# Packed attention operands ordered by key part, and query heads packed through a DRAM scratch on SP's queue

## The chip, the core and the metric
The kernel runs on one core of a Trainium2 chip. The metric is device time in microseconds (us) of one execution; the times given are medians over several executions.

## The reference
The model is two layers, each a cross attention and an expert stage, over 2 batches of 256 tokens of width 128. The context has 2 x 512 tokens. The change touches the attention of the second layer:

```python
def _L1_xattn_ref(Q, K, V, W_Q, b_Q, W_K, b_K, W_V, b_V, W_O, b_O):   # 16 heads of width 8
    q = _split_heads(Q @ W_Q + b_Q)
    k = _split_heads(K @ W_K + b_K)
    v = _split_heads(V @ W_V + b_V)
    scores = jnp.einsum('bhqd,bhkd->bhqk', q, k) * inv_sqrt_dk
    weights = jax.nn.softmax(scores, axis=-1)
    out = jnp.einsum('bhqk,bhkd->bhqd', weights, v)
...
x = x + jnp.tanh(g_xattn[0]) * _L0_xattn_ref(_layernorm(x), ctx_1024, ...)
x = x + jnp.tanh(g_ffn[0]) * _L0_ffn_ref(_layernorm(x), ...)
x = x + jnp.tanh(g_xattn[1]) * _L1_xattn_ref(_layernorm(x), ctx_1024, ctx_1024, ...)
x = x + jnp.tanh(g_ffn[1]) * _L1_ffn_ref(_layernorm(x), ...)
```

## The kernel before, in words
The five engines have programs of their own, written out by hand, and wait for each other on semaphores. The order of the instructions in a program is the order in which its engine runs them; nothing is moved by a planner. DMAs are issued by SP (most), by ACT (two constants and `gateup`) and by POOL.

**Precision by parts.** The scores of the second attention are computed on PE in bf16. So that they come out as in f32, keys and queries are each split into three bf16 parts (high, middle, low), and all nine products of a query part and a key part are summed. With a head width of 8 that is 72 rows, and the nine products of one head become one matmul with 72 contraction rows. `TERMS` is the list of the nine pairs (query part i, key part j); its n-th pair fills the rows 8n to 8n+7 of both packed operands, `kpack` and `qpack`. Before, i is the outer loop. `qpack` lies in the memory of `fc1T_sb` (so it can be filled only once the experts' first product is done, and the trace calls it `fc1T_sb`), `q3` in that of `va0` (`va` in the trace), `q1` in that of `ctxT_sb`. Partitions are the rows; a row of `kpack` holds 16 heads x 1024 keys (32 KB), a row of one batch of `qpack` 16 heads x 256 queries (8 KB).

**Keys.** The parts `k3` (128 partitions, which are 16 heads x 8) are written by SP to a scratch in DRAM, eight transfers, one for each d (L340), so that a row is (part, d) with all heads and keys behind one another. SP waits for them and issues three fills (L343). Fill i takes all 24 scratch rows, key parts 0 to 2, into the 24 rows of `kpack` that belong to query part i. PE waits for `kpack_in` just before the first score (L797).

**Queries of batch 0.** VectorE splits them (L1330 to L1337) and PE packs them: for a head, three matmuls (one for each part) with a 0/1 matrix `selq_bf` that picks the 8 rows of that head and copies them to the rows of the terms (`pack_part`, L717). `selq_bf` serves heads 0 to 7; `selq_up` is the same matrix with its halves exchanged, for heads 8 to 15. Heads 0 to 3 are packed ahead of the loop (`pack_head` copies them on ACT, L1070), the pairs 2 to 7 of heads between the score matmuls of the first six steps (`pack_q`, L722, and `pack` on ACT, L1074).

**Queries of batch 1.** ACT adds the bias (L1109), POOL splits them (L452 to L455), writes the parts to the scratch `q_rows` in eight transfers, one for each d (L457), computes the residual bias (L387, L391), waits for the writes, and loads the packed rows in nine transfers, one for each term (L462).

**The score loop** (L798) runs over units s of four heads j: units 0 to 3 are batch 0, units 4 to 7 batch 1. For each head PE computes the raw scores of two query tiles, `raw_scores(s, j, qt)` (72 x 512 matmuls), VectorE takes each row's maximum (L1380), and a unit's maxima go back as rows of `qpack` (`max_rows`, L1104). Seven steps later PE computes the shifted scores of the head transposed (`scores`), ACT takes the exponential (L1096), and eleven steps later PE multiplies by the values (`weighted`, operand `arena,va`). The raw scores go round a ring of three PSUM banks, so PE is at most three row maxima ahead of VectorE. At step (4, 0) PE waits for the loads of batch 1 (L803). Behind the loop come the projection, a layernorm and the last expert stage; SP loads `down` for it once the loop's last product is done (L346) and stores the result. ACT issues the two loads of `gateup` after the products of the first expert stage (L1061).

Of the kernel before, what the change touches and what calls it, by code (L numbers as in the profile page):

```python
# [25 lines left out]
P = 128  # L26
D = 128
NB = 2
SQ = 256
# [30 lines left out]

TERMS = [(i, j) for i in range(3) for j in range(3)]
NROW = len(TERMS) * DH
# [45 lines left out]
def build(nc, x, small, consts, selq, onerows, gates, rows, ctxT, w0, w1, fc1T, fc2, b2, shGU, shD, gateup, down, kscr, qscr, out):  # L108
    with ExitStack() as ctx:
# [7 lines left out]
        krows = kscr.rearrange("p k s -> (p k) s").rearrange("(j d h) s -> j d h s", j=3, d=DH)  # L117
        qrows = nc.dram_tensor("q_rows", (3, DH, H, SQ), BF16).ap()

# [48 lines left out]
        selq_bf = sb("selq_bf", [P, 3, HPE, NROW], BF16)  # L168
        selq_up = sb("selq_up", [P, 3, HPE, NROW], BF16)
        iota_bf = sb("iota_bf", [P, CAP0], BF16)  # L170
# [12 lines left out]
        def late_view(at, n, pattern, dt=F32, **k):  # L183
# [97 lines left out]

        L = {n: sem("load_" + n) for n in ("x", "small", "const", "const_b", "gates", "rows", "ctx", "selq", "selq_up", "w0", "ctx_b", "w1", "fc1", "fc2",
                                           "b2", "sh", "gu", "down")}

        S = {n: sem(n) for n in (
            "half_set", "vchain", "gchain", "tanh_done", "consts_bf", "bvcol_set", "k0_ps", "v0_ps", "k0_sb",
            "va0_sb", "bias0_ps", "bias0_sb", "xb0", "xb1", "nT0_ps", "nT0_sb", "q0_ps", "q0_sb", "sc0_ps",
            "shift0", "probs0_sb", "p0T_ps", "p0T_sb", "pv0_ps", "att0", "attT0_ps", "attT0_sb", "o0_ps", "nT1_ps",
# [4 lines left out]
            "kpack_in", "nT2_ps", "nT2_sb", "q1_ps", "q1_sb", "q3_sb", "ring_full",  # L293
            "ring_free", "minus_max_set", "mrow_ps", "mrow_sb", "kpack_zero", "qpack_zero", "qp_ps", "qpack_sb", "scr_out", "scr_out_b",
            "qpack1_in", "s1_ps", "probs1_sb", "pv1_ps", "outT1_sb", "attT1_ps", "attT1_sb", "o1_ps", "nT3_ps",
# [9 lines left out]
        FIRSTB = [6, 2, 3, 4]  # L305
        PACKB = [None, None, 2, 3, 4, 5, 2, 3]
        TAILT, TAILO = 7, (6, 7)
# [9 lines left out]
        @block.sync  # L317
        def _(sp):
            sp.dma_start(x_sb[:], x).then_inc(L["x"], 16)
            sp.dma_start(ctxT_sb[:, 0:SK], ctxT[:, 0:SK]).then_inc(L["ctx"], 16)  # L320
            sp.dma_start(ctxT_sb[:, SK:], ctxT[:, SK:]).then_inc(L["ctx_b"], 16)
            sp.dma_start(const_sb[:, K_RANK:], consts[:, K_RANK:]).then_inc(L["const_b"], 16)
            sp.dma_start(w1_sb[:], w1).then_inc(L["w1"], 16)
            sp.dma_start(selq_bf[:], selq).then_inc(L["selq"], 16)
            for half in range(2):
                sp.dma_start(selq_up[half * HPE * DH:(half + 1) * HPE * DH, :, :, :],
                             selq[(1 - half) * HPE * DH:(2 - half) * HPE * DH, :, :, :]).then_inc(L["selq_up"], 16)
            sp.dma_start(fc1T_sb[:], fc1T).then_inc(L["fc1"], 16)
            sp.dma_start(fc2_sb[:], fc2).then_inc(L["fc2"], 16)
            sp.dma_start(shGU_sb[:], shGU).then_inc(L["sh"], 16)  # L330
            sp.dma_start(shD_sb[:], shD).then_inc(L["sh"], 16)
            sp.wait_ge(S["kpack_zero"], 1)
            for j in range(GH):
                sp.dma_start(kpack[MROW + j:KROWS:GH, j::GH, :], onerows[:, j::GH, :]).then_inc(S["kpack_in"], 16)

            sp.wait_ge(S["k3_sb"], 1)
            for d in range(DH):
                sp.dma_start(krows[:, d, :, :].rearrange("j h s -> h j s"), k3[d:P:DH, :, :]).then_inc(S["scr_out"], 16)  # L340
            sp.wait_ge(S["scr_out"], 16 * DH)
            for i in range(3):
                sp.dma_start(kpack[3 * i * DH:3 * (i + 1) * DH, :, :], krows.rearrange("j d h s -> (j d) h s"))\  # L343
                    .then_inc(S["kpack_in"], 16)

            sp.wait_ge(S["pv1_ps"], UNITS)  # L346
            sp.dma_start(down_sb, down).then_inc(L["down"], 16)
            for i in range(NT):
                sp.wait_ge(S["res3"], i + 1)
                sp.dma_start(out[:, i, :], res[3][:, i, :]).then_inc(S["stored"], 16)  # L350
            sp.wait_ge(S["stored"], 16 * NT)
# [3 lines left out]
        def _(pool):  # L355
# [27 lines left out]
            def residual_bias(l, src):  # L383

                pool.wait_ge(S["tanh_done"], 1)
                pool.wait_ge(S[f"bias{l}_sb"], 1)
                link(pool.tensor_scalar(gbias[:, l, :], bias[:, l, :], tanhg[:, l:l + 1], None, ALU.mult))  # L387
                if l:
                    pool.wait_ge(RES, (1 + 1) * NT)
                for i in range(NT):  # L390
                    pool.tensor_tensor(xb_sb[:, i, :], src[:, i, :], gbias[:, l, :], ALU.add).then_inc(S[f"xb{l}"], 1)  # L391

# [58 lines left out]
            pool.wait_ge(S["q1_sb"], NT)  # L451
            link(pool.tensor_copy(q3[:, 0, t], q1[:, t]))  # L452
            link(pool.tensor_tensor(q1r[:, t], q1[:, t], q3[:, 0, t], ALU.subtract))
            link(pool.tensor_copy(q3[:, 1, t], q1r[:, t]))
            link(pool.tensor_tensor(q3[:, 2, t], q1r[:, t], q3[:, 1, t], ALU.subtract))  # L455
            for d in range(DH):
                pool.dma_start(qrows[:, d, :, :].rearrange("i h t -> h i t"), q3[d:P:DH, :, SQ:]).then_inc(S["scr_out_b"], 16)  # L457
            residual_bias(1, res[1])
            pool.wait_ge(S["scr_out_b"], 16 * DH)
            pool.wait_ge(S["qpack_zero"], 1)  # L460
            for n, (i, j) in enumerate(TERMS):
                pool.dma_start(qpack[n * DH:(n + 1) * DH, 1, :, :], qrows[i, :, :, :]).then_inc(S["qpack1_in"], 16)  # L462
            for i in (0, 2):
# [17 lines left out]
        def _(pe):  # L481
# [219 lines left out]
            pe.wait_ge(L["selq"], 16)  # L701
            pe.wait_ge(L["selq_up"], 32)
            ring = [0]
# [13 lines left out]
            def pack_part(h, part, at_bank, col):  # L717
                pick = selq_bf if h < HPE else selq_up
                return mm(bank[0:NROW, at_bank, col:col + SQ], pick[:, part, h % HPE, :], q3[:, part, 0:SQ],
                          start=part == 0, stop=part == 2)  # L720

            def pack_q(pair):  # L722

                if PACKB[pair] == 5:
                    pe.wait_ge(S["q1_sb"], NT)
                elif pair - 4 >= 2:
                    pe.wait_ge(S["qpack_sb"], 2 * (pair - 4) + 2)
                else:
                    pe.wait_ge(S["qpack_sb"], FIRSTB.index(PACKB[pair]) + 1)
                for h in (2 * pair, 2 * pair + 1):  # L730
                    for part in range(3):
                        ins = pack_part(h, part, PACKB[pair], (h % 2) * SQ)
                ins.then_inc(S["qp_ps"], 2)
# [18 lines left out]
            def scores(u, j):  # L752
# [4 lines left out]
                if n >= 2:  # L757
                    pe.wait_ge(S["probs1_sb"], n - 1)
                else:
                    pe.wait_ge(S["qpack_sb"], H)  # L760
                if j == 0:
# [36 lines left out]
            for s in range(UNITS + 5):  # L798
                for j in range(GH):
                    if s < NG:  # L800
                        pe.wait_ge(S["qpack_sb"], s * GH + j + 1)
                    elif (s, j) == (NG, 0):
                        pe.wait_ge(S["qpack1_in"], 16 * len(TERMS))  # L803
                    if s < UNITS:
# [13 lines left out]
                    if (s, j) == (0, 1):  # L818
                        pe.wait_ge(S["nT2_sb"], NT)
                        mm(bank[:, 5, 0:SQ], w1_sb[:, 0, :], normedT[2][:, 2:4, :].rearrange("p i t -> p (i t)"))\  # L820
                            .then_inc(S["q1_ps"], 2)
                    if 2 + s * GH + j < H // 2:
                        pack_q(2 + s * GH + j)
# [169 lines left out]
        def _(act):  # L993
# [88 lines left out]
            for s in range(UNITS + 5):  # L1082
                for j in range(GH):
# [23 lines left out]
                    if (s, j) == (0, 1):  # L1107
                        act.wait_ge(S["q1_ps"], NT)
                        act.activation(q1[:, SQ:], bank[:, 5, 0:SQ], ACT.Identity, bias=vec(V_BQ1)).then_inc(S["q1_sb"], 2)  # L1109
                    if 2 + s * GH + j < H // 2:  # L1110
                        pack(2 + s * GH + j)
# [52 lines left out]
        def _(dve):  # L1164
# [62 lines left out]
            for i in range(NT):  # L1227
                dve.wait_ge(S["o0_ps"], i + 1)
                dve.wait_ge(S["xb0"], i + 1)
                dve.scalar_tensor_tensor(out=res[0][:, i, :], in0=bank[:, 4 + i, 0:D], scalar=tanhg[:, 0:1],  # L1230
                                         in1=xb_sb[:, i, :], op0=ALU.mult, op1=ALU.add).then_inc(RES, 1)
                dve.wait_ge(RES, 0 * NT + i + 1)
                ln_stats(1, i, res[0][:, i, :])
# [107 lines left out]
            def residual3(i):  # L1341

                dve.wait_ge(S["o1_ps"], max(i + 1, 2))
                dve.wait_ge(S["xb1"], i + 1)
                o = bank[:, 1, (2 + i) * P:(3 + i) * P] if i < 2 else bank[:, TAILO[i - 2], 0:D]
# [224 lines left out]
```

## Time and profile before

| | |
|---|---|
| three timed runs, median | 179.2 us |
| lowest and highest | 177.21 and 182.09 us |
| span of the profiled execution, first to last instruction | 177.0 us |
| PE busy | 154.0 us, 87% |
| VectorE (DVE) busy | 107.0 us, 60% |
| ACT busy | 85.1 us, 48% |
| POOL busy | 64.1 us, 36% |
| mean granted TensorE clock | 0.981 of 2.4 GHz |
| DMA | 15.42 MB in 4294 packets |

The profile gives no other time for the profiled execution than its span. Busy shares are of the span; matmul ends are modelled, so a busy PE isn't PE at its peak. PEld is the loading of matmul weights, which overlaps PE. An idle time that stands behind an instruction as `[1.03 <-DMA ...]` is what its engine waited just before it, and what ended the wait. Of the chain that ended last, 62% of the span is PE, 15% DVE, 9% POOL, 5% DMA.

### The profile page before, as it was taken

The page shows a single profiled execution, that of the slowest core. Times are in us where ns is not written, and L with a number is a line of the kernel's source. Part 1 is how long each engine was busy: PE and PEld are TensorE (multiplying, and loading weights), DVE is VectorE, ACT ScalarE, POOL GpSimd, SP SyncE. Part 2 cuts the span into 40 slices and gives each one's busy share as a digit, 9 for nine tenths or more (in the row PEclk, how much of TensorE's full clock was granted, in tenths as well). Part 3 has the DMA queues.
Part 4 walks back from the last instruction along what each step waited for, and adds up shares of the span by engine and source line. Part 5 has one row for each costly group of instructions (what it writes and reads, how often), then busy time and mean ns, then how long its engine had stood idle before and what let it go on. Part 6 is the DMA issues. An engine that isn't in the chain of part 4 may idle for free.

```text
span 177.0 us, 3316 instructions
## 1 busy us (share of the span) xinstructions
PE 154.0 (87%) x1241; PEld 104.8 (59%) x1246; DVE 107.0 (60%) x296; ACT 85.1 (48%) x144; POOL 64.1 (36%) x95
## 2 busy tenths in 40 slices
PE   0499996699999988998997999998986888999994
PEld 0255892673589985763443445444543664599994
DVE  0549848798734367799987889885331568402032
ACT  2124536362046204757975877878961066601110
POOL 6479934786493712199900000000020446000000
PEclk9999999659999999999999999999999999999999
DMA  5999920005587692001440000000004200000002
GB/s 148 390 327 426 400 85 2 0 2 133 134 178 152 135 341 122 0 20 28 74 61 4 0 0 4 0 0 4 0 0 122 119 2 2 0 4 0 4 1 62
DMA packets 4294, 15.42 MB, mean 87 GB/s; under 512 B 949, under 2 KB 1845, under 8 KB 3493
## 3 DMA queue, kind: packets, MB, share of 16 engines
q1 hardware_dynamic: 2980, 11.66, 21.3%
q10 hardware_dynamic: 576, 2.44, 3.9%
q0 software_dynamic: 720, 1.09, 3.0%
q8 instruction: 11, 0.18, 0.5%
q14 instruction: 7, 0.05, 0.1%
HBM read 13.94 MB, written 1.25 MB: 86 GB/s over the span
## 4 chain that ended last, share of the span: by engine, by line
PE 62%; DVE 15%; POOL 9%; DMA 5%; issue 4%; ACT 3%; POOLq 0%; ACTq 0%; DVEq 0%
PE bank L483 55%; PE bank L487 5%; DMA fc1T_sb<-q_rows 3%; POOL fc1T_sb L462 2%; POOL q_rows L457 2%; DVE top L1262 2%; DVE k L1264 2%; DMA x_sb<-in_x 2%; DVE stats L1174 2%; POOL rstd L372 1%; ACT arena L1132 1%; POOL xb L391 1%; DVE normed L1179 1%; DVE meanvar L1175 1%; DVE res_b L1230 1%
## 5 line engine op out<-in xcount | busy, mean ns | idle before, releaser
L1380 DVE TENSOR_REDUCE mx<-bank 128x1 f32<-128x512 f32 x64 | 41.9, 687 | 6.5 <-PE bank L483 6.1
L1096 ACT ACTIVATE arena<-bank 128x1024 f32<-128x1024 f32 x32 | 32.1, 1025 | 9.5 <-PE bank L483 8.9
L368 POOL TENSOR_SCALAR rstd<-meanvar 128x2 f32<-128x2 f32 x10 | 2.2, 223 | 62.0 <-DVE meanvar L1175 62.0
L483 PE MATMUL bank<-kpack,fc1T_sb 72*128 72x512 bf16 x64 | 22.7, 383 | 1.7 <-DMA fc1T_sb<-q_rows 1.0
L483 PE MATMUL bank<-fc1T_sb,kpack 104*128 104x256 bf16 x128 | 19.3, 272 | 0.1
L483 PE MATMUL bank<-arena,va 128*32 128x256 f32 x256 | 18.6, 387 | 0.5 <-ACT outT L1090 0.5
L483 PEld LDWEIGHTS bank<-fc1T_sb,kpack 104*128 104x128 bf16 x128 | 12.0, 97 | 6.2 <-issue 1.6
L483 PEld LDWEIGHTS bank<-kpack,fc1T_sb 72*128 72x128 bf16 x64 | 6.1, 97 | 12.2 <-issue 5.4
L487 PE MATMUL bank<-const_sb,normed 128*128 128x128 f32 x16 | 4.3, 339 | 8.9 <-DVE normed L1179 8.9
L483 PEld LDWEIGHTS bank<-arena,va 128*32 128x32 f32 x256 | 6.2, 108 | 6.8 <-issue 4.3
L487 PEld LDWEIGHTS bank<-const_sb,normed 128*128 128x128 f32 x16 | 2.3, 156 | 12.9 <-issue 7.4
L483 PE MATMUL bank<-selq_bf,zeros_bf 128*128 128x512 bf16 (+1 forms) x37 | 8.8, 370 | 0.5 <-issue 0.3
L483 PE MATMUL bank<-kpack,arena 128*128 128x128 f32 (+1 forms) x72 | 8.6, 278 | 0.0
L1104 ACT CAST fc1T_sb<-bank 8x1024 bf16<-8x1024 f32 x8 | 8.0, 1005 | 0.8 <-PE bank L483 0.6
L483 PEld LDWEIGHTS bank<-kpack,arena 128*128 128x128 f32 x72 | 8.2, 192 | 0.3 <-issue 0.2
L483 PE MATMUL bank<-normedT,shGU_sb 128*128 128x256 f32 (+1 forms) x28 | 7.8, 419 | 0.5 <-DVE starts_int L1440 0.5
L372 POOL TENSOR_TENSOR rstd<-rstd,minus_half 128x2 f32<-128x2 f32 x10 | 7.1, 714 | 1.5
L483 PE MATMUL bank<-kpack,fc_sb 128*128 x64 | 7.4, 276 | 0.2 <-issue 0.2
L483 PEld LDWEIGHTS bank<-kpack,fc_sb 128*128 128x128 f32 x64 | 7.2, 192 | 0.6 <-issue 0.6
L483 PE MATMUL bank<-arena,fc1T_sb 128*128 128x64 f32 x64 | 7.3, 275 | 0.0
L483 PEld LDWEIGHTS bank<-arena,fc1T_sb 128*128 128x128 f32 x64 | 7.2, 192 | 0.0
L483 PE MATMUL bank<-arena 128*128 128x128 f32 (+1 forms) x44 | 6.6, 306 | 0.6 <-DVE arena L1313 0.5
(231 smaller groups left out, 298.9 us busy)
## 6 DMA issues: line engine op xcount, KB each, us to landing
kpack<-k_parts SPq DMA_DIRECT2D x3, 768.0 KB
fc1T_sb<-in_fc1T SPq DMA_DIRECT2D x1, 2048.0 KB, 12.2
fc_sb<-in_fc SPq DMA_DIRECT2D x1, 2048.0 KB, 16.4
fc_sb<-in_gateup ACTq DMA_DIRECT2D x2, 1024.0 KB, 7.3
arena<-in_down SPq DMA_DIRECT2D x1, 1024.0 KB, 4.7
k_parts<-arena SPq DMA_DIRECT2D x8, 96.0 KB, 2.2
fc1T_sb<-q_rows POOLq DMA_DIRECT2D x9, 64.0 KB, 3.0
ctxT_sb<-in_ctxT SPq DMA_DIRECT2D x2, 256.0 KB, 5.0
```

Of the source, the lines that this page charges most:

```text
L368: pool.tensor_scalar(rstd[:, k, i:i + 2].unsqueeze(2), meanvar[:, k, i:i + 2, 1:2], EPS, None, ALU.add)\
L372: pool.tensor_tensor(rstd[:, k, i:i + 2], rstd[:, k, i:i + 2], minus_half[:, i:i + 2], ALU.pow)\
L457: pool.dma_start(qrows[:, d, :, :].rearrange("i h t -> h i t"), q3[d:P:DH, :, SQ:]).then_inc(S["scr_out_b"], 16)
L462: pool.dma_start(qpack[n * DH:(n + 1) * DH, 1, :, :], qrows[i, :, :, :]).then_inc(S["qpack1_in"], 16)
L483: return pe.matmul(o, lhsT, rhs, start=start, stop=stop, **k)
L487: return pe.transpose(o, src, ident[0:n, 0:n])
L1096: act.activation(probs1[:, n % (2 * GH), :, :], bank[:, 2 + 2 * (n % 2):4 + 2 * (n % 2), :], ACT.Exp, scale=SCALE)\
L1104: act.copy(qpack[MROW:KROWS, b, g * GH:(g + 1) * GH, :], bank[MROW:KROWS, r, 0:SQ].unsqueeze(1).to_broadcast([2 * GH, GH, SQ]))\
L1174: link(dve.bn_stats(stats[:, k, i, :], src))
L1262: link(dve.max(top[0:HE, 8 * r:8 * (r + 1)], src))
L1264: link(dve.match_replace(work[:, r % 2, :], top[0:HE, 8 * r:8 * (r + 1)], src, -1.0))
L1380: dve.tensor_reduce(mx1[:, b * 2 + qt, g * GH + j:g * GH + j + 1], bank[:, r, :], AX_X, ALU.max)\
```

## The change
The list of terms is turned: the key part j is now the outer loop, so rows 24j to 24j+23 of both operands belong to key part j, with the query parts 0 to 2 in them. Then:
- fill i of `kpack` puts key part i, eight scratch rows, three times behind one another (a source read with a repeated outermost dimension of 3);
- the three query parts form 24 rows in the order of the scratch, so they are loaded as one transfer, three times in all, into the row groups 0, 24 and 48;
- the scratch of the queries is written in three transfers, one for each query part as soon as that part is split, on SP's queue, and there is one scratch for each batch;
- of batch 0, PE packs heads 0 to 7 only; heads 8 to 15 (`HELD` on) come through the scratch and are awaited at step (2, 0). `selq_up`, its two loads and the last four pairs' packing and copies are gone;
- POOL only splits batch 1, with a semaphore step for each part; all of its query DMAs go;
- two semaphores of the residual become one, counted on.

`PE` waits at the first two shifted scores also for the second batch's queries (`q1_sb`), as they use PSUM bank 5.

```diff
-TERMS = [(i, j) for i in range(3) for j in range(3)]
+TERMS = [(i, j) for j in range(3) for i in range(3)]
+HELD = 8
...
-        qrows = nc.dram_tensor("q_rows", (3, DH, H, SQ), BF16).ap()
+        qrows = [nc.dram_tensor(f"q_rows{b}", (3, DH, H - HELD * (1 - b), SQ), BF16).ap() for b in range(NB)]
...
-        PACKB = [None, None, 2, 3, 4, 5, 2, 3]
+        PACKB = [None, None, 2, 3]
...
             sp.dma_start(selq_bf[:], selq).then_inc(L["selq"], 16)
-            for half in range(2):
-                sp.dma_start(selq_up[half * HPE * DH:(half + 1) * HPE * DH, :, :, :],
-                             selq[(1 - half) * HPE * DH:(2 - half) * HPE * DH, :, :, :]).then_inc(L["selq_up"], 16)
...
             sp.wait_ge(S["scr_out"], 16 * DH)
             for i in range(3):
-                sp.dma_start(kpack[3 * i * DH:3 * (i + 1) * DH, :, :], krows.rearrange("j d h s -> (j d) h s"))\
-                    .then_inc(S["kpack_in"], 16)
+                sp.dma_start(kpack[3 * i * DH:3 * (i + 1) * DH, :, :],
+                             krows[i].unsqueeze(0).to_broadcast([3, DH, H, NB * SK])).then_inc(S["kpack_in"], 16)
+
+            held = slice(HELD * DH, P)
+            for i in range(3):
+                sp.wait_ge(S["q3_sb"], i + 1)
+                sp.dma_start(qrows[0][i].rearrange("d h t -> h d t"), q3[held, i, 0:SQ]).then_inc(S["scr_q"], 16)
+            sp.wait_ge(S["scr_q"], 16 * 3)
+            sp.wait_ge(S["qpack_zero"], 1)
+            for j in range(3):
+                sp.dma_start(qpack[3 * j * DH:3 * (j + 1) * DH, 0, HELD:H, :], qrows[0].rearrange("i d h t -> (i d) h t"))\
+                    .then_inc(S["qpack0_in"], 16)
+            for i in range(3):
+                sp.wait_ge(S["q3_late"], i + 1)
+                sp.dma_start(qrows[1][i].rearrange("d h t -> h d t"), q3[:, i, SQ:T]).then_inc(S["scr_q"], 16)
+            sp.wait_ge(S["scr_q"], 32 * 3)
+            for j in range(3):
+                sp.dma_start(qpack[3 * j * DH:3 * (j + 1) * DH, 1, :, :], qrows[1].rearrange("i d h t -> (i d) h t"))\
+                    .then_inc(S["qpack1_in"], 16)
...
             pool.wait_ge(S["q1_sb"], NT)
-            link(pool.tensor_copy(q3[:, 0, t], q1[:, t]))
+            pool.tensor_copy(q3[:, 0, t], q1[:, t]).then_inc(S["q3_late"], 1)
+            pool.wait_ge(S["q3_late"], 1)
             link(pool.tensor_tensor(q1r[:, t], q1[:, t], q3[:, 0, t], ALU.subtract))
-            link(pool.tensor_copy(q3[:, 1, t], q1r[:, t]))
-            link(pool.tensor_tensor(q3[:, 2, t], q1r[:, t], q3[:, 1, t], ALU.subtract))
-            for d in range(DH):
-                pool.dma_start(qrows[:, d, :, :].rearrange("i h t -> h i t"), q3[d:P:DH, :, SQ:]).then_inc(S["scr_out_b"], 16)
+            pool.tensor_copy(q3[:, 1, t], q1r[:, t]).then_inc(S["q3_late"], 1)
+            pool.wait_ge(S["q3_late"], 2)
+            pool.tensor_tensor(q3[:, 2, t], q1r[:, t], q3[:, 1, t], ALU.subtract).then_inc(S["q3_late"], 1)
             residual_bias(1, res[1])
-            pool.wait_ge(S["scr_out_b"], 16 * DH)
-            pool.wait_ge(S["qpack_zero"], 1)
-            for n, (i, j) in enumerate(TERMS):
-                pool.dma_start(qpack[n * DH:(n + 1) * DH, 1, :, :], qrows[i, :, :, :]).then_inc(S["qpack1_in"], 16)
...
                 for j in range(GH):
-                    if s < NG:
+                    if s * GH < HELD:
                         pe.wait_ge(S["qpack_sb"], s * GH + j + 1)
+                    elif (s * GH, j) == (HELD, 0):
+                        pe.wait_ge(S["qpack0_in"], 16 * 3)
                     elif (s, j) == (NG, 0):
-                        pe.wait_ge(S["qpack1_in"], 16 * len(TERMS))
+                        pe.wait_ge(S["qpack1_in"], 16 * 3)
...
-                    if 2 + s * GH + j < H // 2:
+                    if 2 + s * GH + j < HELD // 2:
                         pack_q(2 + s * GH + j)
```

## Rows read from the trace of the kernel before
**Rows 1.** The page: the span, and PE's busy tenths in 40 slices.
```profile
span 177.0 us, 3316 instructions
...
PE   0499996699999988998997999998986888999994
```
**Rows 2.** The chain of waits that ended last: start us, us, what.
```profile
87.72 6.06 DMA fc1T_sb<-q_rows
93.82 3.23 PE bank L483 x30
...
97.48 6.29 PE bank L483 x58
...
137.23 0.36 DVE res_b L1346
```
**Rows 3.** Waits of PE and of SP: waiter, ended by, total us, times, longest us.
```profile
PE bank L483 <- DMA fc1T_sb<-q_rows: 1.0, 1, 1.0
...
SPq L343 <- DMA k_parts<-arena: 1.6, 1, 1.6
```
**Rows 4.** Stretches: length, busy us (instructions) by engine, granted clock, DMA share, GB/s.
```profile
28.80:32.40 3.60, 2.24 (x13) 1.46 (x12) 3.11 (x15) 2.71 (x8) 1.67 (x5) 0.98 0.01 2
...
34.00:39.00 5.00, 4.89 (x22) 4.50 (x22) 4.33 (x14) 2.65 (x11) 4.48 (x3) 0.50 0.00 2
...
46.00:60.60 14.60, 14.43 (x155) 12.24 (x155) 7.40 (x15) 5.86 (x9) 8.16 (x12) 1.00 0.77 163
...
64.00:67.00 3.00, 2.95 (x24) 2.42 (x23) 2.40 (x11) 0.00 (x0) 0.94 (x2) 1.00 1.01 412
...
71.46:81.38 9.92, 9.34 (x62) 6.31 (x62) 9.01 (x17) 6.09 (x13) 6.39 (x13) 1.00 0.07 18
81.38:92.80 11.42, 10.45 (x85) 5.07 (x84) 10.95 (x21) 10.17 (x12) 6.76 (x14) 1.00 0.35 56
...
86.00:92.00 6.00, 6.00 (x60) 2.75 (x58) 5.71 (x11) 5.00 (x6) 2.22 (x5) 1.00 0.54 77
```
**Rows 5.** DMA issues: ns min/median/max, first and last start; landing; a load's KB and landing.
```profile
L343 SPq DMA_DIRECT2D kpack<-k_parts x3: 344/350/366, 46.0 to 46.8; - x3
...
L340 SPq DMA_DIRECT2D k_parts<-arena x8: 587/594/614, 39.3 to 43.8; - x8
...
L326 SPq DMA_DIRECT2D selq_up<-in_selq x2: 580/632/683, 3.5 to 4.2; - x2
...
L462 POOL DMA_DIRECT2D fc1T_sb<-q_rows x9: 502/508/610, 83.6 to 87.7; - x9
...
DMA to landing us min/median/max: 2.1/3.0/6.1
...
fc_sb<-in_gateup ACTq DMA_DIRECT2D x2, 1024.0 KB, 7.3
```
**Rows 6.** DMA view of 44 to 64 us, 40 slices of 0.5 us.
```profile
GB/s 131 152 188 8 0 393 197 66 131 66 393 197 131 0 66 328 197 197 0 33 328 197 262 0 0 328 197 262 0 0 344 262 197 0 16 115 147 229 328 426
```
**Rows 7.** Timeline of 64 to 82 us: start, us, engine, line, operation, [idle before].
```profile
68.61 0.48 DVE L1330 TENSOR_SCALAR va<-bank,small_sb 128x256 bf16<-128x256 f32 x1 [0.46 <-PE bank L483]
...
69.72 0.29 DVE L1335 CAST va<-ctxT_sb 128x256 bf16<-128x256 f32 x1
...
70.04 0.43 DVE L1337 TENSOR_TENSOR va<-ctxT_sb,va 128x256 bf16<-128x256 f32 x1
...
71.46 0.59 PE L483 MATMUL bank<-kpack,fc1T_sb 72*128 72x512 bf16 x2 [0.22 <-ACT fc1T_sb L1070]
...
72.11 0.82 PE L483 MATMUL bank<-va,selq_bf 128*72 128x256 bf16 x6
...
73.89 0.47 ACT L1109 ACTIVATE ctxT_sb<-bank,small_sb 128x256 f32<-128x256 f32 x1 [0.29 <-PE bank L483]
...
74.43 0.40 POOL L452 CAST va<-ctxT_sb 128x256 bf16<-128x256 f32 x1 [5.10 <-ACT ctxT_sb L1109]
...
76.12 0.67 POOL L455 TENSOR_TENSOR va<-ctxT_sb,va 128x256 bf16<-128x256 f32 x1
```

More of the change, by code:

```diff
@@ L168, in build @@
         selq_bf = sb("selq_bf", [P, 3, HPE, NROW], BF16)
-        selq_up = sb("selq_up", [P, 3, HPE, NROW], BF16)
         iota_bf = sb("iota_bf", [P, CAP0], BF16)
@@ L279, in build @@
         iota_places = late_view(6912, PLACES // 2, "p s -> p s", F16)
-        L = {n: sem("load_" + n) for n in ("x", "small", "const", "const_b", "gates", "rows", "ctx", "selq", "selq_up", "w0", "ctx_b", "w1", "fc1", "fc2",
+        L = {n: sem("load_" + n) for n in ("x", "small", "const", "const_b", "gates", "rows", "ctx", "selq", "w0", "ctx_b", "w1", "fc1", "fc2",
                                            "b2", "sh", "gu", "down")}
@@ L286, in build @@
             "half_set", "vchain", "gchain", "tanh_done", "consts_bf", "bvcol_set", "k0_ps", "v0_ps", "k0_sb",
-            "va0_sb", "bias0_ps", "bias0_sb", "xb0", "xb1", "nT0_ps", "nT0_sb", "q0_ps", "q0_sb", "sc0_ps",
+            "va0_sb", "bias0_ps", "bias0_sb", "xb", "nT0_ps", "nT0_sb", "q0_ps", "q0_sb", "sc0_ps",
             "shift0", "probs0_sb", "p0T_ps", "p0T_sb", "pv0_ps", "att0", "attT0_ps", "attT0_sb", "o0_ps", "nT1_ps",
@@ L293, in build @@
             "kpack_in", "nT2_ps", "nT2_sb", "q1_ps", "q1_sb", "q3_sb", "ring_full",
-            "ring_free", "minus_max_set", "mrow_ps", "mrow_sb", "kpack_zero", "qpack_zero", "qp_ps", "qpack_sb", "scr_out", "scr_out_b",
+            "ring_free", "minus_max_set", "mrow_ps", "mrow_sb", "kpack_zero", "qpack_zero", "qp_ps", "qpack_sb", "scr_out", "scr_q", "q3_late", "qpack0_in",
             "qpack1_in", "s1_ps", "probs1_sb", "pv1_ps", "outT1_sb", "attT1_ps", "attT1_sb", "o1_ps", "nT3_ps",
@@ L390, in residual_bias @@
                 for i in range(NT):
-                    pool.tensor_tensor(xb_sb[:, i, :], src[:, i, :], gbias[:, l, :], ALU.add).then_inc(S[f"xb{l}"], 1)
+                    pool.tensor_tensor(xb_sb[:, i, :], src[:, i, :], gbias[:, l, :], ALU.add).then_inc(S["xb"], 1)
             for i in (0, 2):
@@ L701, in _ @@
             pe.wait_ge(L["selq"], 16)
-            pe.wait_ge(L["selq_up"], 32)
             ring = [0]
@@ L717, in pack_part @@
             def pack_part(h, part, at_bank, col):
-                pick = selq_bf if h < HPE else selq_up
-                return mm(bank[0:NROW, at_bank, col:col + SQ], pick[:, part, h % HPE, :], q3[:, part, 0:SQ],
+                return mm(bank[0:NROW, at_bank, col:col + SQ], selq_bf[:, part, h, :], q3[:, part, 0:SQ],
                           start=part == 0, stop=part == 2)
             def pack_q(pair):
[L724 to L729, printed above, removed]
+                pe.wait_ge(S["qpack_sb"], FIRSTB.index(PACKB[pair]) + 1)
                 for h in (2 * pair, 2 * pair + 1):
@@ L759, in scores @@
                 else:
-                    pe.wait_ge(S["qpack_sb"], H)
+                    pe.wait_ge(S["qpack_sb"], HELD)
+                    pe.wait_ge(S["q1_sb"], NT)
                 if j == 0:
@@ L1109, in _ @@
                         act.activation(q1[:, SQ:], bank[:, 5, 0:SQ], ACT.Identity, bias=vec(V_BQ1)).then_inc(S["q1_sb"], 2)
-                    if 2 + s * GH + j < H // 2:
+                    if 2 + s * GH + j < HELD // 2:
                         pack(2 + s * GH + j)
@@ L1228, in _ @@
                 dve.wait_ge(S["o0_ps"], i + 1)
-                dve.wait_ge(S["xb0"], i + 1)
+                dve.wait_ge(S["xb"], i + 1)
                 dve.scalar_tensor_tensor(out=res[0][:, i, :], in0=bank[:, 4 + i, 0:D], scalar=tanhg[:, 0:1],
@@ L1343, in residual3 @@
                 dve.wait_ge(S["o1_ps"], max(i + 1, 2))
-                dve.wait_ge(S["xb1"], i + 1)
+                dve.wait_ge(S["xb"], NT + i + 1)
                 o = bank[:, 1, (2 + i) * P:(3 + i) * P] if i < 2 else bank[:, TAILO[i - 2], 0:D]
```

## Prediction
> **What bounds the kernel now.** The page's span and its 40 slices come first [rows 1]: PE stands at 9 tenths through most of the 177.0 us. The chain of waits says which work carries the end where the change lies [rows 2]. From 71.46 us it is the score loop of the second attention, eight units of four heads. In the chain there is one hole that belongs to the change: the nine loads of the second batch's packed queries are issued until 87.7, land at 93.8, and only then does the loop go on. The list of waits prices the hole at 1.0 us of idle PE [rows 3]. Behind it the loop runs at 6.7 us a unit on PE, and nothing there is touched. Ahead of it, from 71.46 to 81.38 (the first two units), VectorE's 64 row maxima set the pace: it is busy 9.01 of 9.92 us, and 10.95 of 11.42 in the next two units [rows 4]. So a saving on PE before 92.8 is worth only what VectorE is idle there.
>
> The third thing to read is a transfer that isn't in the chain. The three fills of `kpack` are issued at 46.0 to 46.8 and the score loop waits for them [rows 5]. The DMA view of 44 to 64 us, in slices of 0.5 us, shows how they run [rows 6]: waves of 2.5 us (393, 197, 66, 131 and 0 GB/s add up to 787, times 0.5 us = 393 KB, which is twelve rows of 32 KB). A fill has 24 rows outermost; twelve are in flight at a time. 72 rows are six waves, 15 us at 160 GB/s, over at about 62. PE needs them at 71.4: 9 us of slack, which nothing waits for today.
>
> **The change, part by part.**
>
> Kept out of the sum: the two loads of `selq_up` go (632 ns of issue each [rows 5]); what follows them on SP's queue starts 1.3 us sooner, and its first reader, the expert stage, comes tens of us behind the landing. The merged residual semaphores order the same instructions. POOL keeps its four splitting operations, loses 17 issues of about 0.51 us (8.7 us), and its residual bias is read at 137 us [rows 2].
>
> *Query heads 8 to 15 of batch 0 leave PE.* Four pairs of packing go, 0.65 us of PE each (72.11 to 72.76 [rows 7]), 2.6 us, and four copies on ACT, which isn't late. VectorE sets the pace, idle 0.9 us over the two units, of which 0.4 is the start. I take 0.5 us gained; ends 0 and 2.6.
>
> *Their new path.* The three parts are ready at 69.1, 70.0 and 70.5 (68.61, 69.72 and 70.04 plus durations [rows 7]). Three writes at 0.59 us of SP each end at 71.2; the last landing took 1.6 us in the like place of the keys (SP's wait [rows 3]), so 72.8. Three reads at 0.35 us, 73.9; 24 rows of 4 KB each, 288 KB at the 77 to 160 GB/s of such fills [rows 4, 6], 1.8 to 3.7 us, and 1.2 to be seen: 77 to 79. They are wanted at 81.38. Hidden by 2 to 4 us.
>
> *Batch 1 on SP's queue.* Parts at 74.8, 76.0 and 76.8 (POOL's steps [rows 7]); last write issued 77.4, landed 79.0; reads issued by 80.1; 576 KB in 3.7 to 7.5 us, so 85 to 89 against 92.8. The hole of 1.0 us closes.
>
> *The order of the rows, and so the fills of `kpack`.* The rows are to be ordered by key part, so each fill puts one part into three groups of eight rows: `krows[i].unsqueeze(0).to_broadcast([3, DH, H, ...])`. As many bytes as before, 2.36 MB, as many rows of 32 KB. But the outermost dimension of the source is now 3, where it was 24. The trace shows that the rate goes with that number: 128 outermost rows run at 412 GB/s, 24 at 160, 8 (the old query loads) at 77 [rows 4, 6]. Twelve rows in flight are half of 24; a source with 3 outermost steps can be dealt to 3 lanes. 412 to 426 GB/s over 16 lanes is 26.6 a lane. A 32 KB row then takes 1.23 us at best, and each lane has 24 of them: 29.6 us. Bounds: no loss, if the dealing goes by the destination alone, and 24 times the 2.5 us that a row takes today, 60 us. Today's 2.5 us comes with twelve lanes in 24 neighbouring partitions; with three lanes eight partitions apart the uncrowded 1.23 is the nearer row. On the way the two 1 MB `gateup` loads of ACT's queue [rows 5] use the same lanes (131 KB a lane, 4.9 us): the fills end between 79.3 (the two alternate row by row) and 80.7 (the load goes first). I take 80.0, and 1.2 us to PE's start, the distance between the end of the query flow at 92.6 and 93.82. The score loop starts at 81.2 instead of 71.46: 9.8 us later.
>
> The Trainium skill (DMA: Bandwidth & Descriptors, "Why a DMA increments its semaphore by 16 and not by 1") says that a transfer runs on the largest number of engines up to 16 that divides the outermost dimension of both sides; its "Rules for kernel authors" name a leading broadcast of c copies as held to c engines. By it today's fill has 12 engines, which the waves of twelve bear out, and the new one 3; with the edit costed at nothing, the sum would be 175.5 for the span instead of 186.6. No row here shows a leading dimension of 3.
>
> *What else is late then.* The first writes of queries stand behind the fills on the same lanes and land by about 81.5; SP waits for them, and behind that wait stand the reads (issued to 82.6, in place by 87; wanted at 81.2 + 10 = 91) and the second batch's writes. Those depend on ACT's copy of the second half of the queries, which follows the first score pairs (73.89 is 2.4 behind the start [rows 7]), so 84; POOL's splits end at 86.5, SP's last write 87.1, landed 89, reads issued 90, in place by 95 to 99; wanted at 81.2 + 21 = 102. Both hidden.
>
> *The clock.* PE stands for almost 10 us. After the thin stretch from 28.8 to 34 the granted clock fell to 0.50, 1.2 GHz, and with PE fully busy from 34 it stayed there for 5 us [rows 4]. The first unit's PE work is 4 score pairs at 0.44, 2 pairs of packing at 0.65, 0.2 of transposes and 0.4 of projection: 3.7 us, 7.4 at half clock. Five us of that do 68%, the rest takes 1.2: 6.2 against 4.9 at VectorE's pace, 1.3 lost. Ends 0 and 3 (PE is thinner in the first units without the packing, and the clock could fall again).
>
> **Sum** against the profiled execution: 177.0 + 9.8 - 1.0 - 0.5 + 1.3 = 186.6 us of span. The page gives no time beside the span; the fastest timed run is 177.21, the median 179.2, 2.2 above the span. Forecast for the median: 188.8.
>
> **The rivals.**
>
> *The fills keep their rate.* The dealing goes by the destination's 24 partitions, or in another way that holds the waves. Then the fills end near 62 and only the gains are left: -1.0 and -0.5, with up to +1 if the thinner PE loses clock. Median 177.7, between 176.5 and 179.5. It decides at a rate: 2.36 MB in the 24 us from 46.2 to 70.2 is 98 GB/s; from four lanes up (106, less for `gateup`) nothing is lost. For it: as many bytes and rows, and a destination that is unchanged. Against it: the twelve in flight. 0.18.
>
> *Three lanes, each at today's row time.* 24 x 2.5 = 60 us from 46.2, plus 1.2 and some of `gateup`: start at 108 to 112, +36 to +40 and the rest of the sum: about 216. For it: all three lanes read the same 0.26 MB of scratch at once, and no row shows a lone lane in it. Against it: in waves of 24 neighbouring partitions the lanes crowd each other, three would not. 0.09.
>
> *The scratch becomes the wait at unit 2.* The fills are in time, but heads 8 to 15 are late. The slowest query landing now is 6.1 us [rows 5]; 73.9 + 6.1 = 80.0, still ahead of 81.38. A miss of 1 to 2 us gives 179 to 180. 0.05.
>
> *PE's relief counts in full.* 2.6 to 3.3 us for the four pairs and 1.0 for the hole, if VectorE's idle is really PE's doing: 174.9 to 175.6, just over 2% faster. Against it: VectorE's 95% in these units. 0.05.
>
> **How the numbers follow.** The forecast has what is left, 0.63: between 185 and 194 (lanes 5% off either way 1.5, `gateup` 1, clock 0 to 3, the runs' spread 2). Slower by over 2% (above 182.8; 2% is about what a measurement tells from no change): 0.63 + 0.09 = 0.72. Within 2%: 0.18 + 0.05 = 0.23. Faster: 0.05. The range reaches over the case of kept rate, which holds too much to be left out, and up to lanes a quarter slower than taken (7 us): 177 to 197. Left out are the 0.09, the 0.05 and the edge of 0.18, near 0.17.
>
> **What would show it.** Right: in the DMA view from 46 us on about 80 GB/s until 79 to 80 instead of waves of 160 until 62; a PE wait of 9 to 10 us for `kpack` before the first score; PEclk at 5 behind it; no wait for `q_rows` at units 2 and 4; eight units between 20 and 22 us per four. Wrong: waves of 393 KB as before, or a first score at 71.5; then the first rival holds. A first score behind 100 means the second. A wait for `q_rows` at unit 2 that is the longest of PE's means the third.

## The result, and the profile after
The changed kernel takes 197.46 us (median of 5 runs, 197.06 to 199.31) against 179.2; the ratio is 1.108, 95% interval 1.104 to 1.113. It is slower by 18.3 us. Some executions of every kernel show a lower clock and a time 2% or more above the others: the medians take them in, the ratios with their intervals leave them out, and so do the two times given for the rotated kernel. The forecast of 188.8 had the direction and the place, but half of the size, and the time lies 0.5 us above the range.

The page, span and slices (PE's busy tenths, the granted clock in tenths), beside [rows 1]:

```profile
span 197.5 us, 3251 instructions
...
PE   0799985999999930077899999999898678999995
...
PEclk9999997599999995558555799999999999999999
```
Counted from 1, slices 15 to 17 are a hole in PE. The clock is at 5 in slice 8, as it is about there in the kernel before [rows 4], and twice more: in slices 16 to 18, over the hole and just behind it, and again in 20 to 22, where PE is busy. The chain of waits names the hole (start, us, what):

```profile
47.49 37.76 DMA kpack<-k_parts
85.25 0.05 issue
85.30 1.03 PE bank L493 x2
...
91.13 3.08 DVE mx L1386 x5
...
95.87 21.61 PE bank L493 x119
```
A single piece of 37.8 us, from the issue of the last fill of `kpack` to PE's start; the chain of the kernel before had no fill in it. Beside [rows 3], the longest waits of PE and SP:

```profile
PE bank L493 <- DMA kpack<-k_parts: 14.1, 1, 14.1
...
SPq L350 <- DMA q_rows<-va: 15.9, 1, 15.9
```
PE stands for 14.1 us; the wait for `q_rows` is gone from PE's list, though SP itself stands for 15.9 us behind its first writes of queries: they land only when the fills are over, and its loads go out at 87.2, where the prediction had them by 82.6. The DMA view of 44 to 64 us in slices of 0.5 us, beside [rows 6]:

```profile
GB/s 127 152 176 0 0 0 197 0 33 0 0 197 0 197 0 197 0 0 197 0 147 66 0 131 66 131 66 0 131 66 164 66 131 66 98 328 360 360 459 328
```
Where twelve rows came down in each 2.5 us, three come down in each 1.2 us: 197 GB/s in one slice is 98 KB, three rows of 32 KB, one on each of three lanes (a lane is one of the core's 16 DMA engines; the DMA share of 0.19 at 72 to 85.3 below is three of them). Then the stretches, with the columns of [rows 4]:

```profile
46.80:62.00 15.20, 14.98 (x173) 13.13 (x172) 7.02 (x15) 5.86 (x9) 9.09 (x10) 1.00 0.24 88
62.00:68.00 6.00, 5.50 (x40) 4.48 (x40) 4.08 (x15) 0.54 (x3) 0.94 (x2) 1.00 1.02 283
...
72.00:85.30 13.30, 0.00 (x1) 0.01 (x1) 0.00 (x0) 0.06 (x1) 0.00 (x0) 0.56 0.19 79
85.30:90.60 5.30, 5.30 (x19) 3.74 (x20) 2.58 (x4) 1.43 (x3) 0.22 (x1) 0.50 0.21 65
90.60:94.20 3.60, 2.46 (x9) 0.68 (x7) 3.07 (x6) 0.58 (x1) 3.29 (x7) 0.97 0.18 51
94.20:111.00 16.80, 16.11 (x65) 6.97 (x65) 12.24 (x25) 8.20 (x9) 0.90 (x3) 0.50 0.15 37
111.00:130.00 19.00, 18.97 (x175) 8.81 (x175) 16.31 (x33) 15.73 (x18) 0.00 (x0) 1.00 0.00 1
```
Two losses can be read here. The first score comes at 85.3 instead of 71.46, 13.8 us later. And the clock comes back at 90.6, as foreseen, 5.3 us into the work, but falls again at 94.2 and stays at 0.50 for 17 us. In this profiled run the part from the first score to the end is 112.2 us long (197.5 - 85.3), 6.7 more than before (177.0 - 71.46 = 105.5), though the wait at unit 4 is gone. The profiled run is the longest of the five (199.31 us, with the lowest mean clock, 0.896 against 0.904 to 0.913), so of its 20.5 us over the kernel before, some 2 are not in the median.

### The profile page after: what moved, and what is told of

Same layout as the page of the kernel before. It is cut to its first block, busy times and chain, and to the rows that moved or that the text cites. A ratio compares the mean times of both kernels' runs of the same rounds, so it can differ in the third digit from the quotient of the medians.

```text
span 197.5 us, 3251 instructions
## 1 busy us (share of the span) xinstructions
PE 162.3 (82%) x1222; PEld 106.4 (54%) x1222; DVE 107.5 (54%) x296; ACT 82.8 (42%) x140; POOL 55.4 (28%) x78
## 4 chain that ended last, share of the span: by engine, by line
PE 54%; DMA 22%; DVE 9%; POOL 5%; issue 3%; SPq 3%; ACT 3%; POOLq 0%; ACTq 0%
PE bank L493 50%; DMA kpack<-k_parts 19%; PE bank L497 4%; DVE mx L1386 3%; SPq L337 2%; POOL rstd L386 2%; DMA x_sb<-in_x 1%; DVE stats L1180 1%; DMA k_parts<-arena 1%; POOL arena L432 1%; POOL arena L428 1%; ACT arena L1138 1%; DVE normed L1185 1%; SPq L340 1%; DVE res_b L1236 1%
## 5 line engine op out<-in xcount | busy, mean ns | idle before, releaser
L493 PE MATMUL bank<-kpack,fc1T_sb 72*128 72x512 bf16 x64 | 27.1, 462 | 15.6 <-DMA kpack<-k_parts 14.1
L493 PE MATMUL bank<-fc1T_sb,kpack 104*128 104x256 bf16 x128 | 22.5, 305 | 0.0
L493 PEld LDWEIGHTS bank<-kpack,fc1T_sb 72*128 72x128 bf16 x64 | 6.8, 108 | 27.6 <-DMA kpack<-k_parts 14.4
L493 PE MATMUL bank<-arena,va 128*32 128x256 f32 x256 | 19.5, 403 | 0.5 <-ACT outT L1096 0.5
L493 PEld LDWEIGHTS bank<-fc1T_sb,kpack 104*128 104x128 bf16 x128 | 13.5, 108 | 8.7 <-issue 4.3
L493 PE MATMUL bank<-selq_bf,zeros_bf 128*128 128x512 bf16 (+1 forms) x41 | 10.0, 379 | 0.0
## 6 DMA issues: line engine op xcount, KB each, us to landing
fc_sb<-in_gateup ACTq DMA_DIRECT2D x2, 1024.0 KB, 16.8
```

The lines of the kernel that those rows point to most:

```text
L493: return pe.matmul(o, lhsT, rhs, start=start, stop=stop, **k)
```

## The experiments
**The order alone.** The kernel before, with the turned list and the repeated source of the fills:

```diff
-TERMS = [(i, j) for i in range(3) for j in range(3)]
+TERMS = [(i, j) for j in range(3) for i in range(3)]
...
-                sp.dma_start(kpack[3 * i * DH:3 * (i + 1) * DH, :, :], krows.rearrange("j d h s -> (j d) h s"))\
-                    .then_inc(S["kpack_in"], 16)
+                sp.dma_start(kpack[3 * i * DH:3 * (i + 1) * DH, :, :],
+                             krows[i].unsqueeze(0).to_broadcast([3, DH, H, NB * SK])).then_inc(S["kpack_in"], 16)
```


> The kernel before, with the order of the terms and the three fills of kpack alone taken from the change (outermost source dimension 3). Lanes theory: the fills last from 46 to 84 as in the changed kernel, the first score stands at 85 instead of 71.5, and the time is 192 to 196 us: 13.8 for the late start and 0 to 4 for the clock, which PE's full packing should bring back sooner than in the changed kernel. Rival (the loss sits in the held heads' way through the scratch and SP's queue): 178 to 181 us, first score at 71.5.

Measured: 194.16 us, ratio 1.085 (1.079 to 1.091). PE's wait for the fills, and stretches of the score loop:

```profile
PE bank L483 <- DMA kpack<-k_parts: 13.6, 1, 13.6
```
```profile
84.70:89.00 4.30, 4.26 (x18) 3.06 (x19) 2.35 (x4) 1.09 (x3) 0.00 (x0) 0.59 0.02 10
89.00:94.00 5.00, 4.56 (x34) 3.11 (x33) 4.56 (x10) 2.70 (x6) 4.08 (x8) 1.00 0.03 10
94.00:98.00 4.00, 3.70 (x23) 1.95 (x22) 3.75 (x8) 3.27 (x4) 3.88 (x9) 1.00 0.15 41
```
Two lines of the diff make 15 of the 18 us. The clock comes back at 89 and stays, with all sixteen heads packed on PE. The rival that put the loss into the held heads' path falls.

**The changed kernel with the fills of before.** Rows need not be ordered by query part or by key part. Row group r can pair key part j with query part (j + r) mod 3: all nine pairs are there, a fill is again the plain 24 rows, and a query load is 24 neighbouring rows of a scratch that holds the parts 0, 1, 2, 0, 1 (shown for batch 1; batch 0's lines change alike).

```diff
-TERMS = [(i, j) for j in range(3) for i in range(3)]
+TERMS = [((j + r) % 3, j) for r in range(3) for j in range(3)]
...
-                sp.dma_start(qrows[1][i].rearrange("d h t -> h d t"), q3[:, i, SQ:T]).then_inc(S["scr_q"], 16)
+                for k in range(i, 5, 3):
+                    sp.dma_start(qrows[1][k].rearrange("d h t -> h d t"), q3[:, i, SQ:T]).then_inc(S["scr_q"], 16)
...
-                sp.dma_start(qpack[3 * j * DH:3 * (j + 1) * DH, 1, :, :], qrows[1].rearrange("i d h t -> (i d) h t"))...
+                sp.dma_start(qpack[3 * j * DH:3 * (j + 1) * DH, 1, :, :], qrows[1][j:j + 3].rearrange("i d h t -> (i d) h t"))...
```


> The changed kernel with the fills of before (24 outermost rows of the source): the terms are ordered so that row group r pairs key part j with query part (j + r) mod 3, the query scratch holds parts 0, 1, 2, 0, 1, and each of the three query loads takes 24 rows from it. Lanes theory: fills over at 62, first score at 71.5, no wait for a query load. Clock theory on top of it: PE is thin in units 0 and 1 without the packing, so the clock falls there and the time is 180 to 185 us. Rival (the clock fell only because PE had stood for 14 us): 176.5 to 178.5 us. Rival (scratch path): a wait of some us for q_rows at unit 2.

Measured: 182.02 and 182.19 us, no interval (184.12 is the median over all four runs). The first score is at 71.35 and PE has no wait for `q_rows` or `kpack` left, so the held heads' path is fully hidden. But the kernel is still some 3 us slower than the one before, and its stretches say where:

```profile
71.50:76.50 5.00, 4.25 (x25) 2.63 (x23) 4.48 (x8) 2.52 (x6) 1.95 (x4) 1.00 0.33 92
76.50:81.50 5.00, 3.40 (x12) 1.40 (x13) 4.95 (x10) 1.00 (x1) 2.45 (x6) 0.81 0.21 56
81.50:87.00 5.50, 5.50 (x22) 2.61 (x21) 4.24 (x9) 3.78 (x4) 0.00 (x0) 0.50 0.46 107
87.00:93.00 6.00, 6.00 (x32) 2.46 (x31) 3.63 (x8) 3.37 (x4) 0.00 (x0) 0.50 0.00 1
```
PE never stands for more than 0.7 us, and the clock still falls, at about 80, behind work in which PE is busy 3.40 of 5.00 us.

**The columns given back.** The same kernel with matmuls on zeros in steps 3 to 7 of the loop (the packing that went had stood in steps 2 to 5). `keep_running(3, 5)` is three matmuls of 512 columns into PSUM bank 5, where nothing reads them; a pair's packing has as many columns:

```diff
                     if 2 + s * GH + j < HELD // 2:
                         pack_q(2 + s * GH + j)
+                    if 3 <= s * GH + j < 8:
+                        if s * GH + j == 3:
+                            pe.wait_ge(S["q1_sb"], NT)
+                        keep_running(3, 5)
```


> The kernel with rotated row groups (fills of kpack as before), and three matmuls on zeros of 512 columns in each of the five steps 3 to 7 of the score loop, as many columns as the packing of one pair had. Clock theory: the granted clock stays at full through units 0 to 3, and the time is 176.5 to 178.5 us: 5 to 7 us less than the same kernel without them, and 1 to 1.5 less than the kernel before. Rival (the held heads' path costs the time, not the clock): the matmuls only add work, 184 us or more.

Measured: 178.64 us, ratio 0.996 (0.992 to 1.000).

```profile
76.30:81.50 5.20, 4.52 (x24) 1.86 (x23) 4.97 (x11) 1.00 (x1) 2.67 (x6) 1.00 0.31 85
81.50:87.00 5.50, 4.85 (x32) 2.68 (x30) 5.32 (x11) 4.80 (x5) 0.00 (x0) 1.00 0.30 77
```
Fifteen useless matmuls make the kernel some 4 us shorter (span 176.3 against 180.3 in the profiled runs; 178.5 against 182.1 by the runs that a ratio takes). Work of about the size that the change took from PE gives the clock back. Whether a relieved PE would be worth something at a full clock, no run shows: wherever PE was relieved, the clock fell. With a single matmul in each step instead of three:

> The rotated kernel with one matmul on zeros in each of the steps 3 to 7 in place of three. If a little more PE work in the thin steps is enough, the clock holds and the time is 178 to 179 us as with three. If the clock goes by how full PE is in these steps, it falls again behind them and the time is 181 to 184.

Measured: 182.96 us (all four runs within 0.15), ratio 1.025 (1.022 to 1.028), against 0.996 with three. This kernel too has the wait for `q1_sb` that came in with the fillers, so that wait isn't what helped.

```profile
76.30:81.50 5.20, 4.02 (x15) 1.35 (x16) 5.20 (x11) 1.01 (x1) 2.95 (x6) 0.92 0.40 107
81.50:87.00 5.50, 5.50 (x21) 2.46 (x20) 3.92 (x8) 3.07 (x3) 0.00 (x0) 0.50 0.30 69
```
**The standing, or the thin steps?** In the changed kernel both could cost the clock. First only the standing is filled:

```diff
+            keep_running(60, 5)
             pe.wait_ge(S["kpack_in"], 16 * (3 + GH))
```


> The changed kernel with 60 matmuls on zeros (128x512, bf16, into a bank that nothing reads) ahead of PE's wait for kpack, 13 us of PE work. First score still at 85. If the standing alone costs the clock: 6.7 us less than the changed kernel, 190 to 191 us. If PE's thin first units lose it in any case: the clock is full at 85, falls again near 90 to 95, and the time is 193 to 197. If the clock costs nothing: 197.5 us.

Measured: 196.95 us, ratio 1.097 (1.090 to 1.105). Over the runs that the ratio takes the median is 196.68, 0.8 us less than the changed kernel, whose own runs spread over 2.2 us.

```profile
84.60:89.60 5.00, 4.35 (x25) 2.73 (x25) 4.32 (x7) 2.01 (x4) 1.79 (x4) 1.00 0.29 79
89.60:92.00 2.40, 1.22 (x4) 0.29 (x3) 2.40 (x7) 0.00 (x0) 2.32 (x6) 0.92 0.23 64
92.00:97.00 5.00, 4.71 (x17) 2.21 (x18) 4.36 (x8) 2.23 (x3) 0.30 (x1) 0.50 0.53 118
```
The loop starts at full clock, at 84.6, and loses it at about 92. Then the standing and the steps (the edit of the fifteen matmuls on top):

> The changed kernel with both: 60 matmuls on zeros ahead of PE's wait for kpack, and three in each of the steps 3 to 7 of the score loop. The fills stay on three lanes, so the first score is still at 85. Clock theory: full clock throughout, and the whole of the 6.7 us behind the first score comes back: 190 to 191 us, 13 us of it the late start less 1 for the closed wait at unit 4. Rival: 195 to 197, as with the bridge alone.

Measured: 192.09 us, ratio 1.073 (1.066 to 1.079), 5.4 us less than the changed kernel. The forecast was 190 to 191. The profiled run, at 194.32 the longest of the five, has full clock throughout the loop. Its loop starts at 87.54, when the sixty matmuls are over, and not when the fills are; behind that it takes 105.0 us:

```profile
90.00:95.00 5.00, 3.98 (x20) 1.50 (x19) 4.77 (x10) 1.03 (x2) 4.18 (x9) 1.00 0.14 39
95.00:100.00 5.00, 5.00 (x30) 2.71 (x31) 4.61 (x9) 2.67 (x3) 0.23 (x1) 1.00 0.49 118
```
**The lanes to themselves.** The changed kernel with `gateup` issued by ACT once the fills have landed:

```diff
-            for half in range(2):
-                act.wait_ge(S["fc2_ps"], 2 * (half + 1))
-                act.dma_start(gateup_sb[...], gateup[...]).then_inc(L["gu"], 16)
...
+                    if (s, j) == (1, 0):
+                        act.wait_ge(S["kpack_in"], 16 * (3 + GH))
+                        act.wait_ge(S["fc2_ps"], PR0)
+                        for half in range(2):
+                            act.dma_start(gateup_sb[...], gateup[...]).then_inc(L["gu"], 16)
```


> The changed kernel with the two gateup loads of ACT's queue issued in the score loop, once the fills have landed. The fills have their three lanes to themselves: 24 rows of 1.21 us each, 29.1 us from 46.8, first score at 77 to 78 instead of 85.3. Time 7 to 8 us less, 189.5 to 191. Rival (the fills are slow by themselves, by all lanes reading one stretch of the scratch): first score at 85, 197.5 us.

Measured: 191.47 us, ratio 1.068 (1.061 to 1.075). The first score, and the rate of the fills:

```profile
78.08 1.03 PE L493 MATMUL bank<-kpack,fc1T_sb 72*128 72x512 bf16 x2 [7.10 <-DMA kpack<-k_parts]
```
```profile
46.80:76.50 29.70, 22.99 (x229) 19.38 (x229) 13.19 (x34) 9.05 (x17) 10.99 (x14) 0.99 0.20 83
```
83 GB/s over 29.7 us are three lanes at 27 to 28 GB/s (the mean takes in the end of the scratch's last writes). So the rival, that the fills are slow by themselves, falls, and sharing with `gateup` costs 7.2 us of start (85.30 - 78.08 in the profiled runs; the medians differ by 6.0).

**Eight lanes.** The changed kernel with each fill cut into three plain ones of eight rows:

```diff
-                sp.dma_start(kpack[3 * i * DH:3 * (i + 1) * DH, :, :],
-                             krows[i].unsqueeze(0).to_broadcast([3, DH, H, NB * SK])).then_inc(S["kpack_in"], 16)
+                for r in range(3):
+                    sp.dma_start(kpack[(3 * i + r) * DH:(3 * i + r + 1) * DH, :, :], krows[i]).then_inc(S["kpack_in"], 16)
```


> The changed kernel with each fill cut into three transfers of eight outermost rows (8 rows of 32 KB, source and destination). If the count of lanes alone sets the rate (8 lanes of up to 27 GB/s), the fills are over in 11 to 16 us, the first score stands at 71.5, and the time is that of the rotated kernel, 184 us. If eight lanes crowd each other in eight neighbouring partitions as the query loads of the kernel before did (77 GB/s), the fills take 30 us plus gateup's share, the first score stands at 80 to 85 and the time is 192 to 198 us.

Measured: 199.23 us (198.69 over the runs that the ratio takes), ratio 1.112 (1.101 to 1.122), no better than three lanes. First score, and the fills' rate ahead of `gateup`:

```profile
84.31 1.04 PE L493 MATMUL bank<-kpack,fc1T_sb 72*128 72x512 bf16 x2 [8.91 <-DMA kpack<-k_parts]
```
```profile
47.00:62.00 15.00, 12.62 (x131) 10.89 (x131) 5.98 (x11) 5.86 (x9) 9.09 (x10) 1.00 0.45 62
```
The stretch leaves out the first wave of eight rows; from 46.5 on it is 77 GB/s. So the count of outermost rows isn't all: eight rows in eight neighbouring partitions move no faster than the old query loads, also 77 [rows 4], and no faster than three rows. The lanes are at work meanwhile: a DMA share of 0.45 is seven of 16, at 9 GB/s each, against 26 where three carry 79 GB/s. Why, no run shows.

**What of the change is worth keeping.** The kernel before, with batch 1 alone on SP's queue, in five writes and three plain loads with the rotated groups; POOL's seventeen DMAs go:

> The kernel before, with all 16 heads of batch 0 still packed on PE, rotated row groups (fills as before), and only batch 1 through the scratch on SP's queue (five writes, three loads of 24 rows). The wait of 1.0 us at unit 4 goes and nothing else changes: 178.0 to 178.4 us at a median of 179.2 for the kernel before, a ratio of 0.994. Rival (another wait takes its place, or PE's pace gives it back): ratio 1.000.

Measured: 178.44 us, ratio 0.9956 (0.9905 to 1.0007). The same with the order of the terms and the fills of before, and the repetition on the query side:

```diff
-                sp.dma_start(qpack[3 * j * DH:3 * (j + 1) * DH, 1, :, :], qrows[j:j + 3].rearrange("i d h t -> (i d) h t"))...
+                sp.dma_start(qpack[3 * j * DH:3 * (j + 1) * DH, 1, :, :], qrows[j].unsqueeze(0).to_broadcast([3, DH, H, SQ]))...
```


> Batch 1 alone on SP's queue and all of batch 0 packed on PE, with the repeated outermost dimension of 3 on the query side: terms in the order of before, the fills of kpack as before, three writes, and three query loads whose source is one part, repeated 3 times (8 rows of 8 KB). Lanes theory: each load of 192 KB runs on 3 lanes at 80 GB/s, 576 KB in 7.2 us, from 80 to 88 us, ahead of the 92.8 at which unit 4 wants them: hidden, and the time is that of the kernel with five writes and plain loads, 178.4 us, ratio 0.995. If they land behind 93, a wait for q_rows of some us appears and the ratio is above 1.

Measured: 178.39 us, ratio 0.9946 (0.9906 to 0.9986). It is 0.5% faster than the kernel before, with 1 just outside the interval, and far from the changed kernel. From the version before it (0.9956) and the rotated kernel with fifteen matmuls (0.996) it can't be told apart. Its query loads, in the DMA view of 76 to 96 us, slices of 0.5 us:

```profile
GB/s 0 0 0 0 0 0 6 125 0 120 31 145 0 0 0 49 0 98 49 0 98 82 66 98 82 66 98 82 66 82 66 115 0 0 0 0 0 0 0 0
```
They run from 83.5 to 92, 0.60 MB at a mean of 70 GB/s and 82 in the later half, three lanes' rate. In this run the first score stands at 74.87, 3.4 us later than in the profile of before, so the loads, wanted there at 92.8, are wanted here at about 96: they are some 4 us early, and PE's wait of 1.0 us is gone.

## Why the prediction was right and wrong
- **The fills on three lanes: right.** 29.6 us were said for the lanes alone. Without `gateup`, 83 GB/s and a first score at 78.08 say the same. The rule of the Trainium skill that the prediction cited ("DMA: Bandwidth & Descriptors", "Rules for kernel authors": a leading broadcast of c copies keeps a DMA to at most c engines) holds here: three rows a wave where there had been twelve.
- **`gateup`'s share: too small, a first term that failed.** I took 4.2 us (fills over at 80.0) by adding up bytes, and a first score at 81.2. It came at 85.3. Alone with their lanes the fills let PE start at 78.08, so the sharing costs 7.2 us, 3.0 more than I took and more than the 4.9 that `gateup`'s bytes fill. Why sharing costs more than the bytes stays open; the two loads of `gateup` suffer too, and land 16.8 us after their issue (median) instead of 7.3. The other 1.1 us of the late start are fills that began 0.6 us later than I had them, from 46.8, and landing.
- **The clock: the step that failed.** It stood in the sum as "1.3 lost", with ends 0 and 3, for the 5 us after the standing. That part was right in place, and its size was not far off. What cost was the remark in brackets beside it, that PE is thinner in the first units without the packing "and the clock could fall again": it entered only as the end of 3, not in the sum. By times, filling the standing gave 0.8 us, and filling the thin steps on top of it another 4.6, 5.4 in all; in the kernel whose fills are in time the steps gave 3.6 to 4.0. The profiled runs say the same without the start in it, by the time from the first score to the end: 105.5 us before, 107.1 with the order alone (standing, but packing kept), 112.2 in the changed kernel, 110.0 with the standing filled, 105.0 with the steps filled too; and with fills in time 109.0, 109.6 with one matmul a step and 104.9 with three. So the standing costs 0.8 to 2.2 us and the thin steps 3.6 to 5. Filling the steps of the changed kernel without filling its standing was not tried. The page of before showed the cover: PE 9.34 of 9.92 us busy in the first two units [rows 4], 2.6 of it the packing to be taken away.
- **The packing's relief, 0.5 us gained: neither shown nor refuted.** In the kernels that held their clock the fillers had taken the packing's place on PE (fifteen matmuls of 512 columns for four pairs' packing of 1536 each), so PE wasn't relieved there. What can be said is that relief and clock together were put at 1.3 - 0.5 = 0.8 us lost, and came to 5.4.
- **The held heads hidden, the hole of 1.0 us closed: right.** PE waits for `q_rows` in none of these kernels but the one that kept the old loads (the order alone, 0.8 us).
- Together: 13.8 for the start, 5.4 for the clock with the relief, and -1.0 for the hole are 18.2, measured 18.3. Against the forecast: 4.1 more for the start and 4.6 more for clock and relief are 8.7, and 188.8 + 8.7 = 197.5. That it closes to 0.1 us is in part luck: the start is read in the profiled run and the clock from medians, and the profiled run alone gives 13.8 + 6.7 = 20.5 (197.5 - 177.0).
- The rival "the fills keep their rate" (177.7) was wrong twice: they don't, and where they do (the rotated kernel, 182.1) the clock takes more than the up to 1 us that I allowed it.

## What to carry to other kernels
Count the outermost dimension of both sides of a DMA before reordering what it moves: a repeat put outermost on the large operand cost 14 us, and on the small one it was hidden. Work taken from PE where VectorE set the pace brought no gain that a run here shows, and it cost the clock: look at how full the stretch is without it, since useless matmuls in five steps were worth 4 to 5 us. A transfer with much slack in a profile can still be the one that the change makes late; what shares its lanes can cost more than its bytes (7.2 us against 4.9).

## What the hardware showed beside that
- Between three and twelve outermost rows the rate doesn't follow the count. Three rows, eight partitions apart, moved at 83 GB/s; eight rows in eight neighbouring partitions at 77; twelve in flight of 24 at 163 [rows 4].
- Issuing a fill with the repeated source took SP 0.72 us, against 0.35 for the plain one [rows 5].
- The clock fell without PE ever waiting for long: in the rotated kernel with PE busy 3.40 of 5.00 us, with one filler a step at 4.02 of 5.20, and not with three at 4.52 of 5.20, nor in the changed kernel with both filled at 3.98 of 5.00. What of PE's work decides it, these runs don't settle. Where it had fallen, PE was fully busy at 0.50 for 11.5 us and more before it came back (81.5 to 93), longer than the 5 us of the stretch that I had read it from.
